# Joining the attention part and the expert part of a fused kernel into one program section

**Trace summary.** The page is one execution under the profiler, slowest core; times in us unless marked ns, Lnnn a source line. Parts: engine busy times, 40 slices in busy tenths (PEclk is TensorE's granted clock), DMA queues, the critical chain, the costliest instruction groups (busy, mean ns, idle before and its releaser), DMA issues.

```text
span 1105.6 us, 22718 instructions
## 1 busy us (share of the span) xinstructions
PE 993.7 (90%) x7114; PEld 685.1 (62%) x7114; DVE 699.1 (63%) x1628; ACT 552.1 (50%) x1075; POOL 508.5 (46%) x671
## 2 busy tenths in 40 slices
PE   4799998868999689999999999999989999999930
PEld 3478786646887547656666765667746666666620
DVE  5889988959988435585434558635497333856336
ACT  3566666546888525533334564335554333333313
POOL 2412234865577654344444344443444444454315
PEclk9999999969899889999999999999999999999985
DMA  9900000000000034433336535346345335745442
GB/s 317 365 4 0 0 0 1 1 8 22 14 19 15 6 77 129 106 79 92 90 91 162 149 93 146 93 122 169 97 106 130 90 92 126 200 100 154 96 152 95
DMA packets 137349, 105.27 MB, mean 95 GB/s; under 512 B 84528, under 2 KB 124080, under 8 KB 137264
## 3 DMA queue, kind: packets, MB, share of 16 engines
q1 hardware_dynamic: 123632, 66.88, 23.3%
q0 software_dynamic: 13632, 37.24, 11.3%
HBM read 54.27 MB, written 31.20 MB: 77 GB/s over the span
## 4 chain that ended last, share of the span: by engine, by line
PE 56%; DVE 6%; issue 1%; DMA 1%; ACT 0%; POOL 0%; ACTq 0%; DVEq 0%; SPq 0%; POOLq 0%
PE psum_s L2002 32%; PE psum_o L2021 16%; PE psum_s L2010 5%; PE psum_t L675 2%; PE psum_t L1970 1%; DVE arena L1805 1%; DVE arena L1927 1%; DVE arena L1934 1%; DMA arena<-token_rows 0%; DVE f_stats L1819 0%; DVE w_all L1849 0%; DMA arena<-arena 0%; DMA arena<-sorted_rows,token_of_row 0%; ACT L697 0%; DMA token_rows<-arena,result_row_of_row 0%
## 5 line engine op out<-in xcount | busy, mean ns | idle before, releaser
L2002 PE MATMUL psum_s<-w_all,arena 128*128 x1704 | 393.8, 381 | 12.0 <-DMA arena<-arena 11.2
L1688 POOL DMA_INDIRECT token_rows<-arena,result_row_of_row x142 | 144.5, 1018 | 319.6 <-ACT arena L1770 316.8
L2002 PEld LDWEIGHTS psum_s<-w_all,arena 128*128 128x128 f16 x1704 | 158.5, 98 | 193.5 <-issue 19.4
L2021 PE MATMUL psum_o<-w_all,arena 128*128 x1704 | 209.4, 273 | 10.0 <-DVE arena L1927 10.0
L1934 DVE SCALAR_TENSOR_TENSOR arena<-psum_s,gate_scale,arena 128x512 f32<-128x512 f32 x142 | 106.5, 750 | 171.4 <-PE psum_s L2002 170.1
L2021 PEld LDWEIGHTS psum_o<-w_all,arena 128*128 128x128 f16 x1704 | 164.7, 98 | 54.1 <-issue 15.4
L1927 DVE TENSOR_TENSOR arena<-psum_s,arena 128x512 f16<-128x512 f32 x142 | 97.9, 689 | 132.1 <-ACT arena L1758 131.7
L1770 ACT ACTIVATE arena<-psum_o 128x256 f32<-128x256 f32 x142 | 54.4, 383 | 233.7 <-PE psum_o L2021 233.7
L1674 POOL DMA_INDIRECT arena<-sorted_rows,token_of_row x142 | 142.2, 1002 | 60.0 <-issue 42.9
L1763 ACT ACTIVATE arena<-psum_s,silu_scale 128x512 f32<-128x512 f32 x142 | 97.6, 687 | 111.1 <-PE psum_s L2002 111.1
L1758 ACT ACTIVATE arena<-psum_s 128x512 f16<-128x512 f32 x142 | 84.8, 597 | 30.6 <-PE psum_s L2010 24.4
(11 more groups left out here) (276 smaller groups left out, 1241.2 us busy)
## 6 DMA issues: line engine op xcount, KB each, us to landing
w_all<-in_L_ffn_w SPq DMA_DIRECT2D x24, 512.0 KB, 10.2
arena<-token_rows SPq DMA_DIRECT2D x48, 256.0 KB, 3.2
sorted_rows<-w_all SPq DMA_DIRECT2D x24, 256.0 KB, 2.3
out<-x_sb SPq DMA_DIRECT2D x8, 512.0 KB, 3.0
arena<-token_rows SPq DMA_DIRECT2D x8, 512.0 KB, 7.5
arena<-sorted_rows,token_of_row POOLq DMA_INDIRECT x142, 3.2
arena<-arena SPq DMA_TRANSPOSE x142
token_rows<-arena,result_row_of_row POOLq DMA_INDIRECT x142, 2.4
```

The source lines that it names most:

```text
L1688: nc.gpsimd.indirect_dma_start(rows, bass.IndirectOffsetOnAxis(ap=targets[:, at : at + 1], axis=0), y_row[:, u, :], None).then_inc(s_sent[ ...
L2002: last = nc.tensor.matmul(bank, e_xT[:, u, lx * DC + c, :], w_split[:, bass.ds(e * EW + at, FF)], start=(q == 0), stop=(q == 3 * DC - 1))
L2021: last = nc.tensor.matmul(psum_e, hT[:, lh, c, :], w_split[:, bass.ds(e * EW + at, D)], start=(q == 0), stop=(q == 3 * FC - 1))
```

**Old kernel.**

| what | value |
|---|---|
| timed runs, median | 1113.74 us |
| the profiled execution, its own time | 1107.38 us |
| span of its trace | 1105.6 us |
| TensorE matmul busy (PE) | 993.7 us, 90% |
| VectorE busy (DVE) | 699.1 us, 63% |
| ScalarE busy (ACT) | 552.1 us, 50% |
| GpSimd busy (POOL) | 508.5 us, 46% |
| expert matmuls with w1 and w3 (L2002) | 393.8 us, 1704 of them |
| chain that ended last, share on PE | 56% |

**Reference program.**

```python
x = x + layernorm(attention(layernorm(x), wq, wk, wv, wo))
z = layernorm(x)
for _ in range(2):
    z_norm = rmsnorm(z, norm_w)
    scores = softmax(z_norm @ router_w)
    vals, idx = top_k(scores, 2)          # gates: vals / (sum(vals) + eps)
    for e in range(8):
        mixed += gate[e] * ((silu(z_norm @ w1[e]) * (z_norm @ w3[e])) @ w2[e])
    z = z + mixed
x = x + layernorm(z)
```

**Patch.** The first block is not closed: both parts are one block, each engine runs from the one into the other, and the memory is laid out anew. The row buffers, `silu_a`, `h_row` and `hT` take the place of the rope table (`tab`), `y_row` that of the rotation buffer after it; `z` is cut in three pieces. GpSimd issues the first three gathers after its normalisation of the third-last attention tile (the 14th of 16); SyncE issues the first two turns after its stores of the routed rows. TensorE does the first six matmuls of expert tile 0 ahead of the last projection of attention and the other six behind it; ScalarE does the first silu ahead of its last normalisation.

```diff
-        block_stack = ctx.enter_context(ExitStack())
-        block = block_stack.enter_context(nc.Block())
+        used[0] = -(-routing_words // 8) * 8
+        results = take(slots * 2 * D)
+        z_late = take(NT * D)
+        z_early = [take(2 * D)]
+        used[0] = tab_at
+        x_pair = take(UNROLL * D).bitcast(F16).rearrange("p (u l d) -> p u l d", u=UNROLL, l=2)
+        e_xT = take(UNROLL * D).bitcast(F16).rearrange("p (u g t) -> p u g t", u=UNROLL, g=2 * DC)
...
+        block = ctx.enter_context(nc.Block())
...
# @block.sync
-            for v in range(2):
-                sp.wait_ge(s_first_st[v], 16 * NT // 2)
+            turn_rows(sp, 0)
+            turn_rows(sp, 1)
# @block.gpsimd
             for i in range(NT):
                 normalise(NT + i, FIRST_SPLITS + 2 * (i + 3) if i < NT - 2 else None)
                 for j in FIRST_ROWS[i + 3]:
                     first_rows(j)
+                if i == NT - 3:
+                    for n in range(UNROLL):
+                        fetch(pool, n)
# fetch, at the first tile of a pass
-                    for v in range(2 if k else 0):
-                        pool.wait_ge(s_row_st[v], 16 * PAIRS // 2 * k)
+                    for v in range(2):
+                        if k:
+                            pool.wait_ge(s_row_st[v], 16 * PAIRS // 2 * k)
+                        else:
+                            pool.wait_ge(s_first_st[v], 16 * NT // 2)
# @block.scalar
             step(2 * NT + 1, NT + 1, False, False, True, True, False)
+            silu(act, 0)
             step(2 * NT + 2, NT + 2, False, False, False, True, False)
# @block.tensor
             step(2 * NT, None, False, True, True, True)
+            pe.wait_ge(s_exp, 4 * NT)
+            pe.wait_ge(s_w_lo, NE * NG // SPLITS)
+            pe.wait_ge(s_w_lo_v, NE * NG // SPLITS)
+            pe.wait_ge(s_eid, 1)
+            first_e = expert(pe, 0, 0)
+            inner(pe, 0, first_e, 0)
             step(2 * NT + 1, None, False, False, True, True)
+            inner(pe, 0, first_e, 1)
...
-        block_stack.close()
-        block2 = ctx.enter_context(nc.Block())
...
-            turn(0)
-            turn(1)
...
-            for n in range(AHEAD):
-                fetch(n)
+            for n in range(UNROLL, AHEAD):
+                fetch(pool, n)
...
                     if n:
                         h_hi(n - 1)
-                    silu(n)
+                        silu(act, n)
...
-                    e = expert(k, t)
-                    inner(n, e)
+                    e = expert(pe, k, t)
+                    for m in range(2 if n else 0):
+                        inner(pe, n, e, m)
```

More of the change, by code:

```diff
@@ L184, in sandwich_kernel @@
         v_whole = v_sb.bitcast(F32).rearrange("p (t h) -> p t h", t=NT)
+        tab_at = used[0]
         tab = take(NT * 3 * HD // 2)
@@ L697, in exps @@
             nc.scalar.activation(R.score, R.logit, ACT.Exp).then_inc(s_expl, 1)
-        block_stack = ctx.enter_context(ExitStack())
-        block = block_stack.enter_context(nc.Block())
+        used[0] = -(-routing_words // 8) * 8
+        results = take(slots * 2 * D)
+        z_late = take(NT * D)
+        z_early = [take(2 * D)]
+        assert used[0] <= tab_at, used[0]
+        used[0] = tab_at
+        x_pair = take(UNROLL * D).bitcast(F16).rearrange("p (u l d) -> p u l d", u=UNROLL, l=2)
@@ new lines, in sandwich_kernel @@
+        e_xT = take(UNROLL * D).bitcast(F16).rearrange("p (u g t) -> p u g t", u=UNROLL, g=2 * DC)
+        silu_a = take(FF)
+        h_row = take(FF)
+        hT = take(2 * FF // 2).bitcast(F16).rearrange("p (l c t) -> p l c t", l=2, c=FC)
+        y_row = take(UNROLL * D).rearrange("p (u d) -> p u d", u=UNROLL)
+        z_early.append(take((NT - 2) * D))
+        hot_p = results.bitcast(F16)
+        halves = results.rearrange("p (s g k d) -> p s g k d", s=2, g=2, k=2)
+        last_results = [w[:, 0 : 2 * slots * D].rearrange("p (g k d) -> p g k d", g=slots, k=2)
+                        for w in (results, z_early[1], arena[:, tab_at:], arena)]
@@ new lines, in sandwich_kernel @@
+        f_shift = f_tmp[:, 3, :]
+        row_split = w_all[:, NE * NG * GROUP :].bitcast(F16).rearrange("p (s v l d) -> p s v l d", s=2, v=2, l=2)
+        psum_a, psum_b = psum_s[:, 0:FF], psum_s[:, 512 : 512 + FF]
+        psum_h = psum_s[:, 1024:1536]
+        psum_e = psum_o[:, 0:D]
+        s_z = sem("z_ready")
+        s_half = sem("z_first_expert_added")
+        s_sq = sem("z_squared")
+        s_fetch = [sem(f"x_rows_fetched{u}") for u in range(UNROLL)]
+        s_turned = [sem(f"x_rows_turned{u}") for u in range(UNROLL)]
@@ new lines, in sandwich_kernel @@
+        s_a = sem("a_ready")
+        s_b = sem("b_ready")
+        s_silu = sem("silu_ready")
+        s_h = sem("h_ready")
+        s_th = sem("h_turned")
+        s_h_hi = sem("hT_hi")
+        s_h_lo = sem("hT_lo")
+        s_e = sem("expert_out_ready")
+        s_yrow = sem("y_row_ready")
+        s_sent = [sem(f"y_row_sent{u}") for u in range(UNROLL)]
+        s_row_hi = sem("row_split_hi")
+        s_row_lo = sem("row_split_lo")
+        s_row_st = [sem(f"row_split_stored{v}") for v in range(2)]
@@ new lines, in sandwich_kernel, with z_tile @@
+        s_back = [sem(f"results_loaded{v}") for v in range(2)]
+        s_tok = [sem(f"last_results_loaded{q}") for q in range(NT // slots)]
+        s_fshift = sem("last_shift_ready")
+        s_out_t = sem("out_normalised")
+        s_out_r = sem("out_tile_ready")
+        s_out = sem("out_stored")
+        def z_tile(j, at=0, width=D):
+            words, first = (z_late, NT) if j >= NT else (z_early[1], 2) if j >= 2 else (z_early[0], 0)
+            return words[:, (j - first) * D + at : (j - first) * D + at + width]
@@ new lines, in sandwich_kernel, with column, landed @@
+        PASS = (FULL, MIXED, FULL, MIXED)
+        FIRST = (0, FULL, FULL + MIXED, 2 * FULL + MIXED)
+        ALL = 2 * (FULL + MIXED)
+        def column(k, t):
+            return k % B * FULL + t
+        def landed(u, tiles):
+            return 16 * len(range(u, tiles, UNROLL))
+        Plan = namedtuple("Plan", "load combine root logits softmax pick1 pick2 gates counts starts ranks places experts marks lanes split index")
+        plans = (Plan(None, 3, None, 12, 13, 13, 14, 14, 15, 15, 16, 16, 17, 17, (0,) * 18 + (11, 11, 10), 3, 21),
+                 Plan(16, 18, 26, 27, 28, 29, 30, 31, 32, 33, 34, 35, 36, 36, (0,) * 37 + (8, 8, 8, 8), 27, 41),
+                 Plan(1, 3, 11, 12, 13, 13, 14, 14, 15, 15, 16, 16, 17, 17, (0,) * 18 + (11, 11, 10), 12, 21),
+                 Plan(16, 18, 26, *(None,) * 14))
@@ new lines, in sandwich_kernel, with fetch @@
+        OUT = 29
+        def fetch(pool, n):
+            if n >= ALL:
+                return
+            k = max(q for q in range(len(order)) if FIRST[q] <= n)
+            u, t = n % UNROLL, n - FIRST[k]
+            at = column(k, t)
+            if t == 0:
+                pool.wait_ge(s_index, k + 1)
+                for v in range(2):
[3 more added lines that the diff above has]
+                        pool.wait_ge(s_first_st[v], 16 * NT // 2)
+            if n >= UNROLL:
+                pool.wait_ge(s_turned[u], 16 * (n // UNROLL))
+            rows = x_split[k // B] if k % B else x_split[k // B][0:S, :]
+            nc.gpsimd.indirect_dma_start(
+                x_pair[:, u, :, :].rearrange("p l d -> p (l d)"), None, rows,
+                bass.IndirectOffsetOnAxis(ap=sources[:, at : at + 1], axis=0)).then_inc(s_fetch[u], 16)
@@ new lines, in turn_rows, with silu @@
+        def turn_rows(sp, n):
+            u = n % UNROLL
+            if n >= ALL:
+                return
+            sp.wait_ge(s_fetch[u], 16 * (n // UNROLL + 1))
+            if n >= UNROLL:
+                sp.wait_ge(s_b, n - UNROLL + 1)
+            sp.dma_start(e_xT[:, u, :, :], x_pair[:, u, :, :].rearrange("p l d -> p (l d)"),
+                         transpose=True).then_inc(s_turned[u], 16)
+        def silu(act, s):
+            act.wait_ge(s_a, s + 1)
+            nc.scalar.activation(silu_a, psum_a, ACT.Silu, scale=silu_scale[:, 0:1]).then_inc(s_silu, 1)
@@ new lines, in gate, with expert, inner @@
+        def gate(dve, s):
+            dve.wait_ge(s_b, s + 1)
+            dve.wait_ge(s_silu, s + 1)
+            nc.vector.scalar_tensor_tensor(h_row, psum_b, gate_scale[:, 0:1], silu_a, ALU.mult,
+                                           ALU.mult).then_inc(s_h, 1)
+        def expert(pe, k, t):
+            at = column(k, t)
+            return pe.value_load(expert_of[0:1, at : at + 1], min_val=0, max_val=NE - 1)
+        def inner(pe, n, e, m):
+            u = n % UNROLL
+            if m == 0:
+                pe.wait_ge(s_turned[u], 16 * (n // UNROLL + 1))
+            bank, signal = ((psum_a, s_a), (psum_b, s_b))[m]
+            for q, (c, lx, lw) in enumerate([(c, a, w) for c in range(DC) for a, w in ((0, 0), (1, 0), (0, 1))]):
```

(79 more changed lines are left out.)

**Forecast.** At the seam TensorE was taken to wait for the first expert rows, with the experts bound by TensorE. Starting 8.2 us earlier less 1.0 us for the projection leaves 7.2 us, giving 1106.5 us, 8 in 10 between 1102.5 and 1110.

**After the run.** The kernel needs nearly the same time, 0.47% less.

The changed kernel took 1109.06 us (median of 14 runs) against 1114.41 us for the kernel before (14 runs): ratio 0.9953, 95% interval 0.9935 to 0.9971. Timed again with the kernel before beside it, it took 1107.49 us (7 runs) against 1114.95 (9 runs): ratio 0.994, interval 0.9919 to 0.9961. A tenth run of the kernel before, slow at 1360.6 us with a granted clock of 0.738, is left out there. So the changed kernel is faster, by 5 to 7 us between the medians.

The account below looks back on a forecast made before the run.

Parts of the forecast that it names:

- The start of the gather: At the seam: first gather starts after GpSimd's split of the 14th tile, at 376.19 us; TensorE begins 8.2 us earlier.
- The slow clock: First twelve expert matmuls: as slow as before, 4.79 us, with the last projection between them costing 1 us at half clock.
- The delayed normalisations: End of attention: three gathers hold GpSimd some 3.8 us; the last two normalisations come later but should hide.
- The prediction's way to a slower kernel: First two or three tiles: TensorE's lower clock eats the 7.2 us and more, 1117 us; slower by over 0.5%: 0.03.

Follow-up runs that it names:

- third pair: The changed kernel and the kernel before, each run unchanged a third time: 1107.49 us against 1114.95, ratio 0.994; tiles 665.27 us against 665.05.

**Why the prediction was right, and where it was off.**

The forecast was 1106.5 us, 7.2 us less than before, from a shorter seam between attention and experts. The changed kernel took 1109.06 us against 1114.41 (5.35 less, ratio 0.9953, interval 0.9935 to 0.9971), and on a second occasion 1107.49 against 1114.95 (ratio 0.994, interval 0.9919 to 0.9961). Direction and size hold: the forecast gain lies at the upper end of the first interval (3.2 to 7.2 us) and inside the second.

**Main cause.** The first gather no longer waits for the end of attention: it starts 1.2 us ahead of the end of the last weighted values instead of 6.8 us behind it, and the engines do not wait for each other before the first expert tile. From the last weighted values to the first gated product the kernel before took 18.1, 18.7 and 18.2 us in three executions, the changed one 11.1, 11.4 and 11.2. That is 7 us, and the tail of the program behind the last gated product is the same in all (47.5 us); what the tiles in between do to it is told below. Neither the early gather nor the dropped meeting gained by itself anything that the timed runs could tell.

**The start of the gather.** The prediction let the first gather start when GpSimd ends its split of the 14th tile, and expected the first expert matmul 8.2 us earlier. In the first trace it came 7.8 us earlier, counted from the last weighted values: 8.0 us from the start of the gather, less a gather and a turn that took 3.28 and 3.32 us instead of 3.10 and 3.25. The Trainium skill, page "DMA: Bandwidth & Descriptors", section "Anatomy of one DMA — SWDGE (gpsimd) path", gives such a DMA about 2.0 us fixed, mostly completion, plus its bytes at 436 GB/s; for 128 rows of 1 KB that is an estimate of 2.3 us. The traces have 3.1 to 3.3 us from issue to landing, and they decide; how much of that is fixed no run here shows.

**The slow clock.** The prediction kept the twelve first matmuls at the lower clock level, and put 1.0 us for the projection between them. The granted clock was 1.00 until 382 us, then fell, and was 0.50 from 384 to 389 us. From the first matmul to the first gated product it took 5.6 us, against 4.8 before: 0.8 us given back, where 1.0 was put. The Trainium skill, page "TensorE: Matmul & The Clock Gate", section "What's actually happening", has the throttled state as the default and activity as what releases it, so the clock drops to 1.2 GHz in an idle engine. This trace agrees: the last matmul ahead of the gap ended at 378.60 us, and the clock was 0.59 from 382 to 384; with expert matmuls running from 384.14 it was 0.96 from 389 to 391 and 1.00 over the second tile, from 391 to 393. The sum for the seam is then 7.8 - 0.8 = 7.0 us, where 7.2 was forecast.

**The delayed normalisations.** The prediction let the three gathers hold GpSimd for 3.8 us and called the delay hidden. They held it for 4.0 us (377.39 to 381.40), and the last normalisation ended at 391.09 us, behind the first gated product, which started at 389.74. VectorE's next step for the experts, at 391.87, had waited only 0.21 us, for ScalarE. So it was hidden, but not for the early gathers alone. With the same early gathers, the meeting kept and the first matmuls and silu behind it, the last normalisation ended 9.9 us behind the last weighted values instead of 5.7, and the kernel took 1113.89 us against 1115.37 (ratio 0.9992, interval 0.9973 to 1.0011). The other half alone, no meeting but late gathers, took 1116.23 us (ratio 1.0013, interval 0.9999 to 1.0027). The prediction counted only the earlier gather; it did not say that this gain needs the first matmuls freed from the last normalisations as well. The freeing has two parts, the meeting gone and the new order on TensorE and ScalarE; what each is worth was not run apart.

**What did not happen.** The prediction's way to a slower kernel was a lower clock over the first two or three tiles. It cost nothing: the granted clock was 1.00 from 391 us, where the second tile starts, to 400 us, and the first four steps from tile to tile took 4.36 to 4.38 us, against 4.36 to 4.52 before.

**What the prediction left out.** Some expert tiles are late by about 1 to 2 us at fixed places in both kernels, and the attention part varies between executions, by 6.3 us before and 4.9 us after. In the first profiles both fell against the change: the tiles took 667.5 us after and 662.3 before, so that the spans differ by 0.9 us only. In later executions the kernel before needed 665.3 and 665.1 us for its tiles, the changed one 667.0 and 665.3. Whether the change costs 1 or 2 us there stays open; the third pair shows none.

**What to carry to other kernels.**

At a seam between two parts, look for the first transfer of the next part and ask what it truly waits for: here its data had been stored some 20 us earlier (the last store of the routed rows was issued at 354.0 us, the gather at 377.4), and the memory layout and the meeting kept it back. Moving the transfer and dropping the meeting were each worth nothing that the timed runs could tell, and together 7 us of the seam, since work put ahead on one engine delays what the meeting waits for. To judge a change of a few microseconds, cut the traces into stretches at instructions that both kernels have, and take several executions, for the spans of two single profiles differed by 0.9 us where the stretch that was changed differed by 7.

**Not expected of the hardware.**

Executions of one unchanged kernel differed by 6 us in the attention part alone (377.6 to 383.9 us for the kernel before). And the late tiles stand at the same places in different kernels: tiles 5, 23 and 94 in seven of eight executions, all but the first of the kernel before. At tile 23 of the changed kernel's first execution ScalarE and VectorE answered matmuls that by the records ran at their usual pace 1.2 to 1.4 us late; why is not known.
